# Rounding the cross attention's outputs two batches at a time, with the output projection two ticks later

### What is the reference?

```python
def _div_clamp_fp8(x, scale):
    y = jnp.clip(x.astype(jnp.float32) / scale, -FP8_MAX, FP8_MAX)
    y = y.astype(jnp.bfloat16).astype(jnp.float32)
    return _fp8_roundtrip(y)
...
core = _gqa(q, k, v).reshape(b, s, nh * d)
xout = _gqa(qx, kx, vx).reshape(b, s, nh * d)
cat = jnp.concatenate([core, xout], axis=-1)
catq = _div_clamp_fp8(cat, proj_smooth)
return jnp.einsum('bsi,oi->bso', catq, wproj) * (proj_in_scale * proj_w_scale)
```

### Which lines change?

The five rounding steps of a group are done once for both batches, on 128x1024 elements, in the second batch's turn: two steps in one tick, three in the next. The last group is still rounded batch by batch. The output projection moves from two ticks behind the weighting to four, its input tile has four buffers for two, and the tail's order is new. As the slots come free later, weight loads 36 to 41 are issued a tick later and load 42 only in the next stage. In the first expert stage the first batch's root stands ahead of a weight fetch on GpSimd, and the ten warming multiplies become four ahead of the first batch's transposes and four ahead of the second's.

```diff
--- before.py
+++ after.py
@@ -149,8 +149,8 @@
     PAUSES = (5, 11)
 
     LOADS = {
-        "c": {**{u: [28 + u] for u in range(8)}, **{u: [27 + u] for u in range(9, 16)}},
-        "d": {-1: [43, 44], 0: [45, 46], 1: [47], 2: [48, 49], 3: [50], 4: [51], 5: [52], 6: [53], 7: [54]},
+        "c": {**{u: [28 + u] for u in range(8)}, **{u: [26 + u] for u in range(10, 16)}},
+        "d": {-1: [42, 43, 44], 0: [45, 46], 1: [47], 2: [48, 49], 3: [50], 4: [51], 5: [52], 6: [53], 7: [54]},
         "e": {-1: [55, 56], 0: [57], 1: [58], 2: [59]},
     }
     LOWERS = {
@@ -612,14 +612,17 @@
 
     @block.gpsimd
     def _(pool):
+        def root(g):
+            pool.wait_ge(var_ok, g + 1)
+            pool.tensor_tensor(rstd[:, g:g + 1], var[:, g:g + 1], k.half[:, 0:1], ALU.pow).then_inc(rstd_ok, 1)
         if rms:
             pool.memset(mv[:], 0.0).then_inc(consts, 1)
             w.planned(pool, tag, -1)
+            root(0)
         else:
+            root(0)
             w.fetch(pool, w.BEFORE - 1)
-        for g in range(B):
-            pool.wait_ge(var_ok, g + 1)
-            pool.tensor_tensor(rstd[:, g:g + 1], var[:, g:g + 1], k.half[:, 0:1], ALU.pow).then_inc(rstd_ok, 1)
+        root(1)
         pool.memset(logit[:], -BIG).then_inc(consts, 1)
         pool.memset(taken[:], -BIG).then_inc(consts, 1)
         if m.clipped:
@@ -684,9 +687,11 @@
 
     @block.tensor
     def _(pe):
-        k.keep_clock(pe, 10)
+        k.keep_clock(pe, 4 if last_batch else 10)
         pe.wait_ge(k.small_in, k.SMALL)
         for g in range(B):
+            if g and last_batch:
+                k.keep_clock(pe, 4)
             pe.wait_ge(norm_ok, g + 1)
             for c in range(DC):
                 mm = pe.transpose(TP[:, g, c * P:(c + 1) * P], norm[:, g, c * P:(c + 1) * P], ident[:])
@@ -1279,7 +1284,8 @@
     rsum = sb("rsum", [P, 2, 4])
     prob = sb("prob", [P, 2, 4, P])
     probT = sb("probT", [P, 2, 4, P])
-    cat = sb("cat", [P, 2, 1 if cross else 2, 4, P], BF16)
+    CATS = 4 if cross else 2
+    cat = sb("cat", [P, CATS, 1 if cross else 2, 4, P], BF16)
     QKV, TQ, S, PT, O, F = ps[:, 0:2, :], ps[:, 2:4, :], ps[:, 4, :], ps[:, 5, :], ps[:, 6, :], ps[:, 7, :]
     q4 = QKV[:, 0, :].rearrange("p (h d) -> p h d", d=P)
     rest = QKV[:, 1, :].rearrange("p (h d) -> p h d", d=P)
@@ -1301,8 +1307,9 @@
         mv = sb("mv", [P, 2, NH, 2])
         var = sb("var", [P, 2, NH])
         rstd = sb("rstd", [P, 2, NH])
-        y = sb("y", [P, 4, P], BF16)
-        big = sb("big", [P, 4, P], F16)
+        y = sb("y", [P, 2, B, 4, P], BF16)
+        big = sb("big", [P, B, 4, P], F16)
+        PAIRED = STEPS - 2
         hws = k.cross.hw
         stats_ok, mv_ok, var_ok, rstd_ok, q_out, kv_out, o_read, rounding = k.sems(
             f"{tag}a", "stats_ok mv_ok var_ok rstd_ok q_out kv_out o_read rounding")
@@ -1481,7 +1488,7 @@
                         weights = w.part(wpart, n + j // 2, at, at + D)
                     else:
                         weights = w.part(wpart, n + 1, j * D, (j + 1) * D)
-                    mm = pe.matmul(F[:, b * D:(b + 1) * D], cat[:, u % 2, opart, j, :], weights,
+                    mm = pe.matmul(F[:, b * D:(b + 1) * D], cat[:, u % CATS, opart, j, :], weights,
                                    start=False, stop=True, skip_group_check=True)
             if b == B - 1:
                 mm.then_inc(w.used, PER)
@@ -1490,10 +1497,10 @@
         project_q, project_kv = project(0), project(1)
         if cross:
             stages = [(0, project_q), (0, project_kv), (1, turn_qk), (2, scores), (3, turn_prob), (4, weighted),
-                      (6, out_proj)]
-            tail = [(scores, 1), (turn_qk, 0), (out_proj, 5), (weighted, 3), (turn_prob, 2), (scores, 0),
-                    (turn_prob, 1), (weighted, 2), (out_proj, 4), (out_proj, 3), (weighted, 1), (turn_prob, 0),
-                    (out_proj, 2), (weighted, 0), (out_proj, 1), (out_proj, 0)]
+                      (8, out_proj)]
+            tail = [(scores, 1), (turn_qk, 0), (out_proj, 7), (weighted, 3), (turn_prob, 2), (out_proj, 6),
+                    (scores, 0), (turn_prob, 1), (weighted, 2), (out_proj, 5), (out_proj, 4), (weighted, 1),
+                    (turn_prob, 0), (out_proj, 3), (out_proj, 2), (weighted, 0), (out_proj, 1), (out_proj, 0)]
         else:
             tail = [(project_q, 0), (project_kv, 0), (turn_qk, 1), (scores, 1), (turn_prob, 2), (turn_qk, 0),
                     (out_proj, 3), (weighted, 2), (scores, 0), (turn_prob, 1), (out_proj, 2), (weighted, 1),
@@ -1650,21 +1657,31 @@
 
         def smoothed(u):
             dve.wait_ge(o_ok, u + 1)
-            if u >= 1:
-                dve.wait_ge(cat_ok, u)
+            if u >= 2 * B:
+                dve.wait_ge(cat_ok, (group(u) - 1) * B)
             c = group(u)
-            dve.tensor_tensor(y[:], O.rearrange("p (h q) -> p h q", h=4),
+            dve.tensor_tensor(y[:, c % 2, batch(u)], O.rearrange("p (h q) -> p h q", h=4),
                               k.cross.smooth[:, c * 4:(c + 1) * 4, None].to_broadcast([P, 4, P]),
                               ALU.mult).then_inc(o_read, 1)
 
         def rounds(step):
 
             def f(u):
-                dve.wait_ge(*((o_read, u + 1) if step == 0 else (rounding, 4 * u + step)))
-                if step == 4 and u >= 2:
-                    dve.wait_ge(*summed(u - 2))
-                ins = ROUND_FP8[step](dve, y[:], big[:], cat[:, u % 2, 0])
-                ins.then_inc(*((cat_ok, 1) if step == 4 else (rounding, 1)))
+                if u < PAIRED:
+                    if batch(u) != B - 1:
+                        return
+                    n, many, which = group(u), B, slice(0, B)
+                else:
+                    n, many, which = PAIRED // B + u - PAIRED, 1, slice(batch(u), batch(u) + 1)
+                dve.wait_ge(*((o_read, u + 1) if step == 0 else (rounding, 4 * n + step)))
+                if step == 1 and u >= B:
+                    dve.wait_ge(cat_ok, u + 1 - many)
+                if step == 4 and u >= CATS:
+                    dve.wait_ge(*summed(u - CATS))
+                at = group(u) % 2 * B
+                ins = ROUND_FP8[step](dve, y[:, group(u) % 2, which], big[:, which],
+                                      cat[:, at + which.start:at + which.stop, 0])
+                ins.then_inc(*((cat_ok, many) if step == 4 else (rounding, 1)))
             return f
 
         def second_part(u):
@@ -1673,14 +1690,14 @@
                               cat[:, u % 2, 0].rearrange("p h q -> p (h q)"), ALU.subtract).then_inc(cat_ok, 1)
 
         if cross:
-            rounding_steps = [smoothed] + [rounds(i) for i in range(len(ROUND_FP8))]
-            stages = [(1, normed), (3, reciprocal), (5, rounding_steps[0]), (0, statistics(0)), (5, rounding_steps[1]),
-                      (0, statistics(1)), (5, rounding_steps[2]), (0, aggregate), (5, rounding_steps[3]),
-                      (0, variance), (2, minimum), (5, rounding_steps[4]), (5, rounding_steps[5])]
-            rounded = lambda n: [(f, n) for f in rounding_steps]
-            tail = [(normed, 0), (reciprocal, 2), (minimum, 1), *rounded(4), (reciprocal, 1), *rounded(3)[:4],
-                    (minimum, 0), *rounded(3)[4:], *rounded(2)[:4], (reciprocal, 0), *rounded(2)[4:], *rounded(1),
-                    *rounded(0)]
+            r = [rounds(i) for i in range(len(ROUND_FP8))]
+            stages = [(1, normed), (3, reciprocal), (5, smoothed), (0, statistics(0)), (6, r[2]), (0, statistics(1)),
+                      (6, r[3]), (0, aggregate), (5, r[0]), (0, variance), (2, minimum), (6, r[4]), (5, r[1])]
+            rounded = lambda n: [(f, n) for f in r]
+            tail = [(normed, 0), (reciprocal, 2), (smoothed, 4), (minimum, 1), (r[0], 4), (r[1], 4), (r[2], 5), (r[3], 5),
+                    (r[4], 5), (r[2], 4), (r[3], 4), (r[4], 4), (smoothed, 3), (reciprocal, 1), (minimum, 0),
+                    *rounded(3), (smoothed, 2), (r[0], 2), (r[1], 2), (r[2], 2), (reciprocal, 0), (r[3], 2),
+                    (r[4], 2), (smoothed, 1), *rounded(1), (smoothed, 0), *rounded(0)]
         else:
             scaled, rotary_q, rotary_k = scale(dve), rotary(0), rotary(1)
             stages = [(2, reciprocal), (2, scaled), (3, second_part), (0, rotary_q), (0, rotary_k), (1, minimum)]
```

### Where does the old version spend its time?

One profiled execution on the slowest core, in us unless ns is written; L12 is line 12 of the kernel. 1 busy time (PEld: TensorE's weight loads), 2 busy tenths in 40 slices (PEclk: granted clock), 3 DMA queues, 4 the chain that ended last, 5 costly groups with the idle time before them and its releaser, 6 DMA issues.

```text
span 391.9 us, 8041 instructions; the slowest of 8 cores (384.4 to 391.9 us)
## 1 busy us (share of the span) xinstructions
PE 358.0 (91%) x2814; PEld 284.1 (73%) x2814; DVE 276.5 (71%) x855; ACT 247.6 (63%) x556; POOL 149.6 (38%) x199
## 2 busy tenths in 40 slices
PE   8999899999999878799999978776999879999996
PEld 3688478888874457688888866354766648888885
DVE  5866478999986867799999999655457444444444
ACT  1767067475556859989999983175778636653231
POOL 4343204224144154666565554274364231320000
PEclk9999799999999989999999999999799998999999
DMA  5999998999999996988675961739999953998000
GB/s 98 126 156 153 154 143 114 158 156 154 155 157 148 154 128 77 128 97 115 83 100 87 132 85 14 122 42 164 159 162 124 148 70 78 143 149 114 2 0 28
DMA packets 20808, 44.82 MB, mean 114 GB/s; under 512 B 4240, under 2 KB 5280, under 8 KB 20768
## 3 DMA queue, kind: packets, MB, share of 16 engines
q0 software_dynamic: 17280, 43.00, 77.9%
q1 hardware_dynamic: 3344, 1.04, 1.5%
q10 hardware_dynamic: 144, 0.26, 0.2%
HBM read 87.02 MB, written 0.26 MB: 223 GB/s over the span
## 4 chain that ended last, share of the span: by engine, by line
PE 38%; DVE 21%; issue 18%; POOL 12%; DMA 6%; ACT 4%; DVEq 0%; POOLq 0%; ACTq 0%
PE ps L716 15%; PE ps L753 5%; POOL ca_rstd L1353 5%; DVE ca_nq L1617 4%; DMA w_upper<-in_b_w 4%; DVE ca_stats L1591 3%; PE ps L104 3%; POOL w_upper L195 3%; PE ps L1421 3%; PE ps L1484 3%; POOL w_lower L220 3%; DMA w_upper<-in_e_w 2%; PE ps L1449 2%; DVE ca_y L1656 2%; DVE ca_mv L1601 1%
## 5 line engine op out<-in xcount | busy, mean ns | idle before, releaser
L716 PE MATMUL ps<-m_XT,w_upper 128*128 128x256 bf16 x512 | 87.1, 276 | 0.4 <-DVE m_XT L816 0.2
L211 ACT ACTIVATE w_lower<-w_upper 128x1536 bf16<-128x1536 bf16 (+2 forms) x52 | 70.2, 1356 | 3.8 <-DMA w_upper<-in_e_w 3.8
L716 PE MATMUL ps<-m_XT,w_lower 128*128 128x256 bf16 x256 | 70.5, 275 | 0.0
L716 PEld LDWEIGHTS ps<-m_XT,w_upper 128*128 128x128 bf16 x512 | 50.5, 99 | 7.4 <-DVE m_XT L816 1.0
L753 PE MATMUL ps<-w_upper,m_hT 128*128 128x256 bf16 x256 | 43.6, 273 | 0.8 <-DVE x L911 0.6
L1421 PE MATMUL ps<-w_upper,ct_xs 128*128 128x256 bf16 (+1 forms) x256 | 34.2, 249 | 1.1 <-DVE ct_xs L1199 1.1
L753 PE MATMUL ps<-w_lower,m_hT 128*128 128x256 bf16 x128 | 34.9, 273 | 0.0
L676 ACT ACTIVATE m_hT<-m_hid 128x512 bf16<-128x512 f32 x32 | 20.0, 626 | 22.2 <-DVE m_hid L877 15.3
L220 POOL DMA_DIRECT2D w_lower<-in_b_w x16 | 14.0, 872 | 47.1 <-ACT w_lower L211 31.8
L104 PE MATMUL ps<-still 128*128 128x512 bf16 x98 | 29.6, 444 | 1.2 <-DVE still L99 1.2
L890 DVE TENSOR_TENSOR m_hT<-m_hid,m_hT 128x512 bf16<-128x512 f32 x32 | 22.0, 687 | 11.9 <-ACT m_hT L676 11.9
(11 more groups left out here) (244 smaller groups left out, 912.2 us busy)
## 6 DMA issues: line engine op xcount, KB each, us to landing
w_upper<-in_b_w POOLq DMA_DIRECT2D x16, 384.0 KB, 13.0
w_lower<-in_b_w POOLq DMA_DIRECT2D x16, 384.0 KB, 12.2
w_upper<-in_e_w POOLq DMA_DIRECT2D x16, 384.0 KB, 10.0
w_lower<-in_e_w POOLq DMA_DIRECT2D x16, 384.0 KB, 10.4
w_upper<-in_c_w POOLq DMA_DIRECT2D x16, 320.0 KB, 8.5
w_lower<-in_c_w POOLq DMA_DIRECT2D x16, 320.0 KB, 6.0
w_upper<-in_d_w POOLq DMA_DIRECT2D x4, 384.0 KB, 7.4
w_lower<-in_d_w POOLq DMA_DIRECT2D x4, 384.0 KB, 7.0
```

Source lines behind the costliest of these rows:

```text
L211: act.activation(self.parts[1][:, s, cols], self.parts[0][:, s, cols], ACT.Copy, scale=-1.0).then_inc(self.negated, 1)
L716: mm = pe.matmul(GU[:, 2 * (u % 2) + half, blocks(f)], w.part(a, FIRST + u, at, at + P), XT[:, b, ch, :], start=(ch == 0 and (a, b) == PRO ...
```

### What were the times without the change?

| what | before |
|---|---|
| time, median of 3 runs | 391.32 us |
| the profiled execution's own time | 393.67 us |
| its span on the slowest core (cores: 384.4 to 391.9) | 391.9 us |
| TensorE busy | 358.0 us, 91% |
| VectorE busy | 276.5 us, 71% |
| ScalarE busy | 247.6 us, 63% |
| GpSimd busy | 149.6 us, 38% |
| VectorE busy from 180 to 220 us, in the cross attention | 39.16 of 40 us |
| TensorE busy from 180 to 220 us | 39.49 of 40 us |

### What happened to the run time?

Change in run time: +2.0%.

The changed kernel takes 398.89 us, median of 4 runs (397.60 to 400.02), beside 391.09 us for the kernel before (390.65 to 391.61): a ratio of 1.0205, 95% interval 1.0174 to 1.0236. It is slower by 8 us, where 390.7 us with a range of 389.0 to 392.4 had been forecast.

The account below looks back on a forecast made before the run. Each stage is bound by its own loop, cross attention's ticks by VectorE and GpSimd's root. Sum: 391.32 - 0.85 (expert stage) + 0.5 (tail) - 0.1 = 390.9, leaned to 390.7 us; range 389.0 to 392.4.

Parts of the forecast that it names:

- The load plan: Weight loads issued a tick later in the cross attention: the prediction gave no term for them.
- Uneven ticks: Cross attention: odd ticks 6.34 us, even ticks 5.74 with VectorE idle behind GpSimd's root; mean 6.04 us, no gain.
- The prices of the paired steps: VectorE in cross attention: a paired scalar step costs 0.32 us, a paired addition or subtraction 0.60 us.
- The tail: End of cross attention: reciprocal behind five paired steps instead of five single ones and another smoothing; stage ends 0.5 us later.
- The expert stage: First projection's path loses two of ten warming multiplies: 0.85 us less, if the clock still rises as early.
- The other side that was named: Odd ticks lose 0.34 us, even ones regain little as TensorE holds 5.9; with late tail 392.4 us; slower 0.24.

### Why was the prediction wrong?

The changed kernel takes 398.89 us and not 390.7. The main cause is a weight load that comes too late, which the prediction did not look at.

- **The load plan, put at nothing without a reason.** The change delays the loads of chunks 36 to 41 by one tick, since the later output projection frees their slots later, and leaves ScalarE's negations of them where they were. A load issued at 192.80 us landed 7.67 us later, and ScalarE was due to negate it 4.6 us after the issue; it stood for 3.07 us with the evacuation of queries and keys behind it, and the tick grew to 7.92 us. The later loads alone, put into the kernel before, cost 5.2 of the 8 us (ratio 1.0132, 1.0074 to 1.0191). The changed kernel with its negations one tick later took 394.77 us and was 2.9 us over the kernel before instead of 8.0. This is the failed step: the prediction compared engines within the tick and gave no term to the distance between a load and its use. The diff's load table, set beside the kernel's table of negations, shows it: load in tick 10, negation in tick 11, a tick of 6.0 us; and the profile before already had "384.0 KB, 7.4" us to landing for this tensor.
- **Uneven ticks: right in kind, a little too small.** It said that fewer VectorE instructions would bring nothing, since in even ticks VectorE would wait for GpSimd's root, and forecast 6.34 and 5.74 us. The ticks without a stall are 6.48 and 5.87 us, and in the even ones VectorE does stand 0.56 us for the root. With the negations a tick later the stalls are gone, and fifteen ticks take 89.6 us for 88.0 before, so this costs 1.6 us where the prediction had it cancel. The prices of the paired steps were met: 0.33 us from one start to the next for 0.32, and 0.59 for 0.60. What was missed is what the small steps had been good for, as the section on the hardware shows.
- **The tail: right in kind, less than half the size.** The forecast was 0.5 us later, because the reciprocal now stands behind five paired steps and a smoothing. With the stalls gone the tail takes 21.6 us for 20.4, so 1.2 us. That reciprocal comes 7.8 us behind the last variance for 6.7, and two smoothings then wait about 1.1 and 0.4 us for TensorE. How much of this is the new order and how much the paired steps was not taken apart.
- **The expert stage: a gain on the path, none seen in the time.** Forecast was 0.85 us for two warming multiplies fewer. Where the path runs over them, on a core with a fallen clock, it took 7.8 us with ten multiplies and 6.3 with four and four (one core of each), but with this part alone the kernel measured 0.9997 (0.9974 to 1.0021) of the kernel before. Whether 0.85 us is gained in the time stays open.
- **The other side that was named was the wrong one.** It gave 392.4 us by uneven ticks and the tail. With the later negations those two are about what is left, 2.8 us in the stage; the loss beyond them is the wait for weights. Its reason for the even ticks, that TensorE would hold them near 5.9 us, is not what the trace shows: they are 5.87 us long, but from 175 to 225 us VectorE waits for GpSimd's root alone (core 3, negations a tick later).

The sum as measured in the stage's traces: 5.6 us for waits on weights, 1.6 for uneven ticks, 1.2 for the tail, together 8.4 in the medians of the cores. The stage also starts 1.2 us earlier (its first variance at 134.8 us for 136.0), so these parts need not add up to the 8.0 us in the time of the slowest core.

The Trainium skill, "DMA: Bandwidth & Descriptors", section "Anatomy of one DMA — SWDGE (gpsimd) path", fits a transfer at 2.0 us and a microsecond for each 436 KB; that makes an estimate of 2.9 us for these 393,216 bytes. The trace does not agree: 7.67 us, on a core whose DMA engines moved 103 GB/s from its issue to its landing, with another transfer, the lower half of an earlier chunk, issued 0.6 us ahead. By the Trainium skill's figure the later load would have had room; the measurement decides.

### What carries over to other kernels?

When a change frees a buffer later, follow the loads that wait for it to their first reader, and compare the room in microseconds (from issue to the reader's turn, not the ticks between them) with the landing time that the profile has for that transfer. ScalarE stalled here for 3.07 us at a chunk that nothing needed before the next stage, with work of the running tick behind it; so the use should slip with its load. And merging small instructions paid nothing here: VectorE's work fell, and it then stood for GpSimd's root, 0.27 us in odd ticks and 0.56 in even ones, so that a pair of ticks grew from 12.0 to 12.34 us.

### What did the runs show of the hardware?

**Small independent instructions hide the gap between dependent ones.** VectorE in one odd tick of the changed kernel, core 3, by the timeline:

```profile
198.25 0.41 DVE L1094 TENSOR_SCALAR ca_big<-ca_big 128x1024 f16<-128x1024 bf16 x1
198.58 0.29 DVE L1598 BATCH_NORM_STATS2 ca_stats<-ca_kv 128x6 f32<-128x128 f32 x1
...
198.97 0.68 DVE L1095 TENSOR_TENSOR ca_y<-ca_y,ca_big 128x1024 f16<-128x1024 bf16 x1
199.56 0.51 DVE L1608 BATCH_NORM_AGGREGATE ca_mv<-ca_stats 128x2 f32<-128x6 f32 x6
200.11 0.17 DVE L1616 TENSOR_SCALAR ca_var<-ca_mv 128x6 f32<-128x6 f32 x1
```

The variance needs the aggregates. With nothing between, it starts 0.55 us behind their start, when they are finished. Before, a rounding step stood between (timeline of the kernel before, core 3):

```profile
188.54 0.28 DVE L1591 BATCH_NORM_STATS2 ca_stats<-x_kv 128x6 f32<-128x128 f32 x1
188.74 0.28 DVE L1088 TENSOR_SCALAR ca_big<-ca_y 128x512 uint16<-128x512 uint16 x1
188.93 0.50 DVE L1601 BATCH_NORM_AGGREGATE ca_mv<-ca_stats 128x2 f32<-128x6 f32 x6
189.35 0.26 DVE L1089 TENSOR_SCALAR ca_big<-ca_big 128x512 f16<-128x512 bf16 x1
189.52 0.16 DVE L1609 TENSOR_SCALAR ca_var<-ca_mv 128x6 f32<-128x6 f32 x1
```

It starts 0.42 us behind the aggregates, and the variance follows 0.17 us later, that is 0.59 us with a step's work included. Taking the step out thus brought 0.04 us of its 0.17. In even ticks the same happens one place earlier: the aggregates start 0.31 us behind the last statistics (192.58 to 192.89), for 0.20 us from that to the rounding step that stood there (188.54 to 188.74). These gaps, 0.13 us in odd ticks (0.55 for the 0.42 at which the rounding step used to start) and 0.11 in even ones, are about the difference between the ticks forecast and measured.

**Doubling a rounding step.** For twice the elements, a scalar step lasts 0.41 us for 0.28, and 0.33 us from start to start for 0.19; so of two single steps' 0.38 us of an otherwise filled queue, a pair saves 0.05. The Trainium skill, "VectorE: DVE Perf Modes", section "The TRN2 errata", puts the measured fixed term of one VectorE operation at about 150 cycles, an estimate of 0.16 us at the same section's 0.96 GHz; the durations agree, as 0.28 less the 0.13 that 512 more elements cost is 0.15. But with 0.28 us of duration and 0.19 from start to start, 0.09 of that 0.15 runs beside the next independent instruction, and can't be saved by merging.

**The waits follow from room and landing, chunk by chunk.** With the later loads alone, each one tick ahead of its reader, the waits on core 3 were 2.8, 0, 0.6, 2.3 and 0.8 us for five successive chunks. Their room, from issue to ScalarE's turn, was 4.6, 7.0, 5.5, 4.9 and 6.5 us: a long wait gives the next chunk more of it. The four loads that ScalarE waited for (all but the second) landed 7.5, 6.1, 7.1 and 7.2 us after their issue. The one of 6.1 us had no transfer issued just ahead of it, the other three had one 0.6 us ahead; and the 7.1 us are for 256 KB, the others for 384. That the transfer ahead makes the difference is not shown, as there is one load without it.
